# Low-rank projections started with the first rows of x, and the folding of the head weights spread over the rounds of batches 3 to 8

## The chip, the cores and the metric

One core of a Trainium2 chip runs the whole kernel. The metric is device time in microseconds (us) of one execution, as a median over runs. The engines are named as in the profile: PE is TensorE (matrix products and transposes), PEld its weight load, DVE is VectorE, ACT is ScalarE, POOL is GpSimd, and SP is SyncE, which issues most of the DMA transfers.

## The reference, cut to what matters

```
B, S, D, DFF = 16, 256, 256, 1024          # batches, tokens, model width
H, QL, KL, NOPE, ROPE = 16, 192, 64, 128, 64
mod = (silu(c) @ wmod).reshape(B, 6, 1, D)
sa, ca, ga, sb, cb, gb = six parts of mod
ga, gb = (2*(g >= 0) - 1) * max(|g|, 0.25)  # of each gate g
h  = layernorm(x) * (1 + ca) + sa
q  = rmsnorm(h @ wq_a.T, q_norm_w) @ wq_b.T       # low rank 192, then 16 heads of 128 + 64
kv = h @ wkv_a.T                                  # 64 latent + 64 rope columns
k_nope, v = split(rmsnorm(kv[:64], kv_norm_w) @ wkv_b.T)
x  = x + ga * (causal softmax attention(q, k with rope, v)) @ wo.T
h  = layernorm(x) * (1 + cb) + sb
x  = x + gb * (h + router-weighted gelu FFN(h))
```

## The kernel before, in words

The kernel is written with its instruction order by hand, one stream for each engine, and semaphores between them. It has an early part, an attention part and a feed-forward part. Streams pass from a stage to the next through semaphores that `leave` raises and `enter` waits for.

The early part has two stages.

**The setup stage** loads the weights, then x in four pieces (`load_x`, 8 tiles of 128 tokens each). TensorE turns wq_a and wkv_a into `wa_t` (L432 to L434), computes the modulation rows, and then folds the weights of the heads, so that attention need not expand the latent for every head: it turns wo (L459, 32 transposes, eight groups of four), and for each of eight pairs of heads multiplies wkv_b's value half with wo (L472, the *output fold*, kept as `wout_hi` and `wout_lo`) and wq_b with wkv_b's key half (L479 to L482, the *query fold*, kept as `wq_hi`, `wq_lo` and a mixed tile). ScalarE and VectorE copy each result out of PSUM (L1138, L1142, L1145, L1146; L800, L804). Here `key_t` and `qn_t` are also the places in which wo, wq_b and wmod wait. VectorE computes the gates with `gate_sign` and the row modulations, which are stored to DRAM as `mod_rows`.

**The projection stage** goes over the 16 batches. For batch b: VectorE makes the statistics (`bn_stats`, in blocks of 8 tiles) and normalises two tiles (`normed`); TensorE turns them (`turn_x`, L498); ScalarE applies shift and scale (`modulated`, L1159); TensorE multiplies them with `wa_t` (`project_x`, L509, eight instructions a batch in the trace); ScalarE squares and sums (`squares`, L1169, L1170); GpSimd makes the reciprocal root (`rms`, L1405, L1407, L1411); VectorE scales the rows and multiplies with the rope tables (`rows`, L839 to L844); GpSimd completes the keys (`finish_keys`, L1416, L1422); TensorE turns queries and keys (`turn_rows`, L520 to L522); ScalarE keeps them in `qn_t` and `key_t` (`keep_rows`, L1176 to L1178). Each engine handles in one round parts of several batches: TensorE turns x of b + 2, projects b + 1 and turns rows of b - 1.

Attention starts when all streams have left this stage. Its code and that of the feed-forward part, L558 and on for TensorE, are the same in both kernels but for line numbers and two waits for the mask and rope tables.

Of the kernel before, what the change touches and what calls it, by code (L numbers as in the profile page):

```python
# [26 lines left out]
F32 = mybir.dt.float32  # L27
F32R = mybir.dt.float32r
# [3 lines left out]
P = 128  # L32
# [14 lines left out]
SWAP16 = [(i + 16) % 32 for i in range(32)]  # L47
RUNS = [(half, g) for g in range(2) for half in range(2)]


def adaln_layer(nc, x, wq_a, q_norm_w, wq_b, wkv_a, kv_norm_w, wkv_b, wo, router_w, router_b,
# [3 lines left out]
    with ExitStack() as ctx:  # L55
# [7 lines left out]
        bank = [ctx.enter_context(nc.psum_tensor(f"bank{i}", [P, 512], F32)) for i in range(8)]  # L63
# [19 lines left out]
        mod_h = sb("mod_h", [P, 2, 2 * D])  # L83
        mod_g = sb("mod_g", [P, 2, D])
# [9 lines left out]
        gate_a = sb("gate_a", [P, D])  # L94
# [8 lines left out]

        h2 = sb("h2", [P, 2, NT * D])
# [15 lines left out]
        inv_n = sb("inv_n", [P, 2 * NT], F32, a_ctx)  # L120
# [5 lines left out]
        w_ctx = ExitStack()  # L126
        wa_t = sb("wa_t", [P, KD * WA], F32, w_ctx)


        s_ctx = ExitStack()  # L130
        wqa_nat = sb("wqa_nat", [P, 2, D], F32, s_ctx)
        wkva_nat = sb("wkva_nat", [P, D], F32, s_ctx)
        c_nat = h2[0:B, :, :].rearrange("p s (a d) -> p (s a) d", a=2)
        silu = sb("silu", [B, D], F32, s_ctx)
        silu_t = sb("silu_t", [P, KD * B], F32, s_ctx)
        mod_nat = sb("mod_nat", [B, 6 * D], F32, s_ctx)
# [3 lines left out]
        qw = sb("qw", [P, 2], F32, s_ctx)  # L140
        kw_row = sb("kw_row", [P, KL], F32, s_ctx)
        wkv_nat = sb("wkv_nat", [P, NH * 2, KL], F32, s_ctx)
        wo_t = sb("wo_t", [P, NH, D], F32, s_ctx)

        wqn_nat = qn_t0[:, 0:NH * QL].rearrange("p (h r) -> p h r", h=NH)
        wqp_nat = lat[:, 0:NP * QL].rearrange("p (h r) -> p h r", h=NP)
        wo_nat = key_t[:, :].rearrange("p (t n) -> p t n", t=2)
        wmod_nat = qn_t1[:, 0:KD * 6 * D].rearrange("p (k n) -> p k n", k=KD)
        s_ctx.close()


        p_ctx = ExitStack()
        xhat = sb("xhat", [P, 2, NT * D], F32, p_ctx)
        mod_col = sb("mod_col", [P, 2, 4], F32, p_ctx)
        h_t = sb("h_t", [P, 2, KD * S], F32, p_ctx)
        sq_junk = sb("sq_junk", [P, 2, NT, QL + KL], F32, p_ctx)
        sumsq = sb("sumsq", [P, 2, 2 * NT], F32, p_ctx)
        rms_mid = sb("rms_mid", [P, 2, 2 * NT], F32, p_ctx)
        rms_var = sb("rms_var", [P, 2, 2 * NT], F32, p_ctx)
        rms_r = sb("rms_r", [P, 2, 2 * NT], F32, p_ctx)  # L160
        qn = sb("qn", [P, 2, NT * QL], F32, p_ctx)
        keys = sb("keys", [P, 2, NT * P], F32, p_ctx)
        kr_cos = sb("kr_cos", [P, 2, NT * DR], F32, p_ctx)
        kr_sin = sb("kr_sin", [P, 2, NT * DR], F32, p_ctx)
        p_ctx.close()
        w_ctx.close()
# [36 lines left out]
        ld_ident = sem("ld_ident")  # L203
        ld_small = sem("ld_small")
        ld_first = sem("ld_first")
        ld_mod = sem("ld_mod")
        ld_wo = sem("ld_wo")
        ld_heads = sem("ld_heads")
        ld_x = [sem(f"ld_x{n}") for n in range(4)]
        mod_stored = sem("mod_stored")  # L210
        ld_c = sem("ld_c")
        ld_kwr = sem("ld_kwr")
        kv_scaled = sem("kv_scaled")
        ld_kv = sem("ld_kv")
        exp_c = sem("exp_c")
        vec_step = sem("vec_step")
        pool_step = sem("pool_step")
        silu_done = sem("silu_done")
        s_wa_t = sem("s_wa_t")
        s_wa_sb = sem("s_wa_sb")  # L220
        s_silu_t = sem("s_silu_t")
        s_silu_sb = sem("s_silu_sb")
# [3 lines left out]
        s_modt = sem("s_modt")  # L226
        mod_t_done = sem("mod_t_done")
# [13 lines left out]
        p_mod = sem("p_mod")  # L241
# [6 lines left out]
        p_t = sem("p_t")  # L248
        p_kept = sem("p_kept")
# [69 lines left out]

        def last_batches(b, n):  # L320

            return isinstance(b, int) and b + n >= B
# [5 lines left out]
        def _(sp):  # L328
# [6 lines left out]
            x_tiles = x_sb[:, :].rearrange("p (n d) -> p n d", d=D)  # L335

            def load_x(i):
                n = B * NT // 4
                sp.dma_start(x_tiles[:, n * i:n * i + n, :], x_rows[:, n * i:n * i + n, :]).then_inc(ld_x[i], 16)
# [12 lines left out]
            for i in range(4):  # L352
                load_x(i)
# [8 lines left out]
            leave(sp, "sync")  # L362
            leave(sp, "sync")


# [51 lines left out]
        def _(pe):  # L417
# [18 lines left out]
            for k in range(KD):  # L436
                last = nc.tensor.transpose(bank[2][:, k * B:k * B + B], silu[:, k * P:k * P + P], ident[0:B, 0:B])
# [1165 lines left out]
```

## Time and profile before

| what | value |
|---|---|
| median of 3 runs | 947.01 us (945.81 to 947.40) |
| the profiled execution | 946.95 us |
| its span | 945.2 us |
| busy: PE | 895.1 us (95%) |
| busy: PEld | 801.1 us (85%) |
| busy: DVE | 634.4 us (67%) |
| busy: ACT | 627.5 us (66%) |
| busy: POOL | 683.8 us (72%) |

The span runs from the first to the last instruction of the profiled execution. Busy times are sums over it. A busy PE says nothing of the clock at which it ran, which stands beside it in the windows (PEclk: 1.00 is the upper level of 2.4 GHz, 0.50 the lower, 1.2 GHz). The early part fills the first 139.7 us.

### The profile page before, as it was taken

Reading aid. Unit: us, or ns where it says so; the run is one execution under the profiler, and the core shown is the slowest. Engines: PE = TensorE matmul, PEld = TensorE weight load, DVE = VectorE, ACT = ScalarE, POOL = GpSimd, SP = SyncE. Lnnn points to the kernel's source line nnn. Section 1 sums busy time; section 2 is a strip of 40 time slices with the busy share of each in tenths; the row PEclk is TensorE's granted clock in tenths of the full one; section 3 lists DMA queues with packets and bytes.
Section 4 is the critical chain, followed back from the end, with each engine's and each line's share of the span. In section 5 each row is a group of like instructions: output and inputs, shape, how many; then the busy total and the mean of one; then the engine's idle time right before and its main releaser. Section 6 shows DMA issues by size and latency. Waiting matters only on the chain.

```text
span 945.2 us, 24251 instructions
## 1 busy us (share of the span) xinstructions
PE 895.1 (95%) x6920; PEld 801.1 (85%) x6920; DVE 634.4 (67%) x2752; ACT 627.5 (66%) x2110; POOL 683.8 (72%) x896
## 2 busy tenths in 40 slices
PE   4888878999999999999999999999999899999996
PEld 1545647889999998999999899999988799999996
DVE  2268745666766766767667667667677688888874
ACT  1336765777777777778777777777776655555553
POOL 2006646888888889888888888888888466666663
PEclk9559988999999999999999999999999999999999
DMA  8900000000000000000000000000002112212111
GB/s 277 256 0 1 1 18 22 2 8 0 6 6 0 6 0 6 6 0 6 6 0 6 6 0 6 0 5 6 0 6 76 43 29 56 55 55 55 55 44 40
DMA packets 23534, 27.61 MB, mean 29 GB/s; under 512 B 2016, under 2 KB 20528, under 8 KB 23248
## 3 DMA queue, kind: packets, MB, share of 16 engines
q1 hardware_dynamic: 22656, 26.68, 9.9%
q10 hardware_dynamic: 816, 0.54, 0.2%
q0 software_dynamic: 32, 0.03, 0.1%
q8 instruction: 13, 0.21, 0.1%
q14 instruction: 17, 0.14, 0.0%
HBM read 22.99 MB, written 4.26 MB: 29 GB/s over the span
## 4 chain that ended last, share of the span: by engine, by line
PE 84%; POOL 4%; DVE 4%; issue 3%; SPq 2%; ACT 1%; DMA 1%; POOLq 0%; DVEq 0%; ACTq 0%
PE bank L579 17%; PE bank L605 9%; PE bank L423 9%; PE bank L425 9%; PE bank L424 9%; PE bank L590 8%; PE bank L558 3%; PE bank L559 3%; PE bank L564 3%; PE bank L565 3%; PE bank L560 3%; PE bank L509 1%; SPq L344 1%; PE bank L479 1%; SPq L351 1%
## 5 line engine op out<-in xcount | busy, mean ns | idle before, releaser
L1470 POOL TENSOR_TENSOR probs<-probs,row_inv 128x256 f32<-128x256 f32 (+1 forms) x256 | 210.0, 842 | 38.8 <-DVE row_inv L923 31.0
L1241 ACT ACTIVATE probs<-scored,row_min 128x128 f32<-128x128 f32 (+1 forms) x512 | 226.1, 444 | 1.5 <-DVE row_min L897 0.4
L895 DVE CUSTOM_DVE_ANT_0 scored<-bank,mask_pad 128x128 f32<-128x128 f32 x256 | 73.2, 286 | 119.8 <-issue 108.6
L1251 ACT ACTIVATE pt<-bank 128x384 f32<-128x384 f32 x128 | 63.1, 493 | 123.8 <-PE bank L590 123.8
L579 PE MATMUL bank<-key_t,query 128*128 (+2 forms) x512 | 109.3, 336 | 1.2 <-POOL query L1460 1.2
L1455 POOL TENSOR_TENSOR pe_rot<-pe_rot,rope 128x256 f32<-128x256 f32 x128 | 96.1, 751 | 19.3 <-DVE pe_rot L908 15.2
L1458 POOL TENSOR_TENSOR query<-pe_rot,pe_cos 64x256 f32<-64x256 f32 x128 | 92.8, 725 | 23.4 <-ACT query L1231 17.8
L897 DVE CUSTOM_DVE_ANT_0 scored<-bank,mask_pad 128x256 f32<-128x256 f32 x256 | 107.4, 419 | 0.0
L590 PE MATMUL bank<-ident,probs 128*128 128x128 f32 x768 | 105.3, 273 | 1.6 <-DVE pt L916 1.0
L579 PE MATMUL bank<-key_sw,query 128*128 (+2 forms) x512 | 105.4, 329 | 0.0
L590 PEld LDWEIGHTS bank<-ident,probs 128*128 128x128 f32 x768 | 90.3, 140 | 17.5 <-POOL probs L1470 5.5
L1460 POOL TENSOR_TENSOR query<-pe_rot,pe_cos 64x256 f32<-64x256 f32 x128 | 93.7, 732 | 10.0
L1241 ACT ACTIVATION_READ_ACCUMULATOR probs<-scored,row_min 128x1 f32 x512 | 96.5, 188 | 0.0
L907 DVE TENSOR_TENSOR pe_cos<-bank,rope 128x256 f32<-128x256 f32 x128 | 54.3, 425 | 53.6 <-PE bank L565 50.8
L605 PE MATMUL bank<-pt,lat_now 128*64 128x256 f32 (+1 forms) x1024 | 90.3, 329 | 0.0
L558 PE MATMUL bank<-q_hi,wq_hi 128*128 128x256 f32 x256 | 83.9, 328 | 4.4 <-ACT q_hi L1213 2.3
L579 PEld LDWEIGHTS bank<-key_sw,query 128*128 128x128 f32 x512 | 77.8, 192 | 6.7
L605 PEld LDWEIGHTS bank<-pt,lat_now 128*64 128x64 f32 x1024 | 64.0, 137 | 22.8
L579 PEld LDWEIGHTS bank<-key_t,query 128*128 128x128 f32 x512 | 69.2, 193 | 7.6 <-issue 5.3
L423 PE MATMUL bank<-wq_hl,act_hi 128*128 128x256 f32 x256 | 73.4, 287 | 1.2 <-DVE act_lo L1027 1.1
L1027 DVE TENSOR_TENSOR act_lo<-act_full,act_hi 128x512 fp32r<-128x512 f32 x64 | 60.0, 939 | 21.4 <-ACT act_full L1343 21.2
L423 PE MATMUL bank<-wout_hi,o_hi 128*128 128x256 f32 x256 | 72.3, 283 | 1.7 <-DVE o_lo L927 1.6
(170 smaller groups left out, 2770.1 us busy)
## 6 DMA issues: line engine op xcount, KB each, us to landing
x_sb<-in_L_attn_hidden_states SPq DMA_DIRECT2D x4, 1024.0 KB, 12.8
mod_h<-mod_rows SPq DMA_DIRECT2D x16, 256.0 KB, 3.5
out_x<-f_out SPq DMA_DIRECT2D x16, 256.0 KB, 2.1
key_t<-in_L_attn_wo SPq DMA_DIRECT2D x1, 2048.0 KB, 17.5
mod_g<-mod_rows SPq DMA_DIRECT2D x16, 128.0 KB, 2.9
gate_a<-mod_rows SPq DMA_DIRECT2D x16, 128.0 KB, 2.9
qn_t<-in_L_ffn_w SPq DMA_DIRECT2D x2, 1024.0 KB, 7.7
qn_t<-in_L_wmod SPq DMA_DIRECT2D x1, 1536.0 KB, 9.5
```

Source lines behind the costliest of these rows:

```text
L423: mm(out_ap, lh, rh, start=start, stop=False, **kw)
L424: mm(out_ap, ll, rh, start=False, stop=False, **kw)
L558: mm(dst[tile], wq_hi0[:, w[tile]], q_hi0[:, :], start=(tile == 0), stop=False, skip_group_check=True)
L579: last = mm(bank[1 + j][:, q0:q0 + n], query[:, p % 2, j * S + q0:j * S + q0 + P], key, start=(q0 == 0), stop=True, skip_group_check=True)
L590: last = nc.tensor.transpose(bank[3 + j][:, n * P:n * P + P], probs[:, p % 2, j, n * P:n * P + P], ident[:, :])
L605: last = mm(bank[5 + i // 2][64 * j:64 * j + 64, (i % 2) * S + S - n:(i % 2) * S + S], lat_now[:, k * KL:k * KL + KL], pt[:, i, j, c0:c0 + ...
L897: v.tensor_tensor_reduce(out=o[:, P:SCORE], in0=s[:, P:SCORE], in1=mask_pad[:, :], scale=-SCALE, scalar=3.0e38, op0=ALU.add, op1=ALU.min, ...
L1241: last = a(probs[:, p % 2, j, c], scored[:, p % 2, j, c], ACT.Exp, scale=-1.0, bias=row_min[:, p % 2, n:n + 1], accum_out=row_sum[:, p % 2 ...
L1455: g.tensor_tensor(pe_rot[:, p % 2, :], pe_rot[:, p % 2, :], rope[:, S:2 * S], ALU.mult).then_inc(pool_step, 1)
L1458: g.tensor_tensor(query[0:64, p % 2, S:2 * S], pe_rot[0:64, p % 2, :], pe_cos[0:64, p % 2, :], ALU.add).then_inc(pool_step, 1)
L1460: g.tensor_tensor(query[64:128, p % 2, 0:S], pe_rot[64:128, p % 2, :], pe_cos[64:128, p % 2, :], ALU.add).then_inc(a_query, 1)
L1470: last = g.tensor_tensor(part, part, inv[:, :, t:t + 1].broadcast_to([P, 2, n]), ALU.mult)
```

## The change: what it does

Both stages of the early part become one, without a barrier in it, and its loops are written out batch by batch.

- **Loads.** x comes in five pieces of 4, 4, 8, 8 and 8 tiles (`GROUPS`). The first two pieces go right behind the first third of wmod (shift and scale of the first norm); then wo in two transfers, wkv_b, the third piece, wq_b, the rest of x, and mask, rope and small tables. The other two thirds of wmod are loaded after the eighth query fold, into the place of wq_b.
- **First shift and scale.** TensorE makes them in turned form at once (wmod is the stationary operand, 16 columns for the batches), in place of rows that are turned; silu is computed on the turned c. The copies to `mod_col` are gone.
- **Folds.** The 24 fold steps (for each of eight pairs of heads: turn wo, query fold, output fold) are issued in the rounds b = 3 to 8, four in a round, between the pieces of the projection (`absorbed`), with banks 6 and 7 in turn. TensorE, ScalarE and VectorE have the same four places in their rounds.
- **The projection's round.** `project_x` handles one tile at a call; the queries and the keys are turned by two calls, and until batch 8 they share bank 1, so that the turn of the keys waits for ScalarE's copy of the queries (`p_kq`). `rows` is six operations over both tiles in place of ten. `squares` scales its input, so `rms` is two operations in place of three.
- **GpSimd's order.** `finish_keys(b)` now comes ahead of `rms(b + 1)`. Scaling wkv_b by its norm weight is cut in eight pieces, two behind each of the rounds 1 to 4.
- **Late modulation.** The matmuls for the remaining modulation parts stand at rounds 11 and 13; VectorE's gate operations behind batch 13.
- **Places in SBUF.** Weights that wait for folding lie in the late halves of `qn_t` and `key_t`.

```
+GROUPS = [(0, 4), (4, 8), (8, 16), (16, 24), (24, 32)]
+FIRST, EACH = 3, 4
+DONE = FIRST + 3 * NP // EACH
...
+        def absorbed(b, place):
+
+            k = (b - FIRST) * EACH + place
+            return (k // 3, k % 3, bank[6 + k % 2]) if FIRST <= b < DONE else (0, None, None)
...
-            sp.dma_start(wmod_nat, wmod.rearrange("(k p) n -> p k n", p=P)).then_inc(ld_mod, 16)
+            sp.dma_start(wmod_nat[:, :, :], mod_in[:, :, 0:2 * D]).then_inc(ld_mod, 16)
+            load_x(0)
+            load_x(1)
             heads = wq_b.rearrange("(h d) r -> d h r", d=DN + DR)
-            sp.dma_start(wkv_nat[:, :, :], wkv_b.rearrange("(h d) c -> d h c", d=P)).then_inc(ld_kv, 16)
-            sp.dma_start(wo_nat, wo.rearrange("(t p) n -> p t n", p=P)).then_inc(ld_wo, 16)
-            sp.dma_start(wqn_nat, heads[0:DN, :, :]).then_inc(ld_heads, 16)
+            for t in range(NT):
+                sp.dma_start(wo_nat[t], wo[t * P:t * P + P, :]).then_inc(ld_wo, 16)
+            sp.dma_start(wkv_nat, wkv_b.rearrange("(h d) c -> d h c", d=P)).then_inc(ld_kv, 16)
+            load_x(2)
+            sp.dma_start(wqn_nat[:, :, :], heads[0:DN, :, :]).then_inc(ld_heads, 16)
...
+            load_x(3)
+            load_x(4)
+            sp.dma_start(mask_pad[:, :], mask_in).then_inc(ld_rope, 16)
+            sp.dma_start(rope[:, :], rope_rows).then_inc(ld_rope, 16)
...
+            sp.wait_ge(s_wq, NP)
+            sp.dma_start(wmod_late, mod_in[:, :, 2 * D:6 * D]).then_inc(ld_mod_late, 16)
...
+            for n in range(4):
                 for k in range(KD):
-                    last = mm(bank[5 + n][0:B, :], silu_t[:, k * B:k * B + B], wmod_nat[:, k, n * 512:n * 512 + 512],
+                    last = mm(bank[7][:, n * B:n * B + B], wmod_nat[:, k, n * P:n * P + P], silu_t[:, k * B:k * B + B],
                               start=(k == 0), stop=(k == KD - 1))
...
+            def turn_k(n):
+
+                pe.wait_ge(p_norm, n + 1)
+                if n < DONE - 1:
+                    pe.wait_ge(p_kq, n + 1)
+                else:
+                    pe.wait_ge(s_wq_lo, NP)
+                    pe.wait_ge(p_kk, n)
+                to = bank[1 if n < DONE - 1 else 6]
...
+            turn_x(0)
+            project_x(0, 0)
+            turn_x(1)
+            project_x(0, 1)
+            for b in range(B + 1):
+                if b + 1 < B:
+                    project_x(b + 1, 0)
+                absorb(b, 0)
+                if b + 2 < B:
+                    turn_x(b + 2)
+                absorb(b, 1)
+                if b + 1 < B:
+                    project_x(b + 1, 1)
+                absorb(b, 2)
+                if b >= 1:
+                    turn_q(b - 1)
+                absorb(b, 3)
+                if b >= 1:
+                    turn_k(b - 1)
+                if b in (DONE + 2, DONE + 4):
+                    modulation((b - DONE - 2) // 2)
...
+                for c0, n0, n1 in ((0, 0, P), (S, P, QL)):
+                    v.tensor_tensor(qn[:, s, c0:c0 + NT * (n1 - n0)].rearrange("p (t c) -> p t c", t=NT), src[:, :, n0:n1],
+                                    r[:, :, 0:1].broadcast_to([P, NT, n1 - n0]), ALU.mult)
...
+            for b in range(B):
+                rows(b)
+                absorb(b, 0)
+                absorb(b, 1)
+                if b in (1, 5, 9):
+                    shift(2 + b // 4)
+                if b + 3 < B:
+                    normed(b + 3)
+                absorb(b, 2)
+                absorb(b, 3)
+                if b in (0, 3, 7):
+                    statistics(2 + (b + 1) // 4)
+                if b in (DONE + 2, DONE + 4):
+                    modulation((b - DONE - 2) // 2)
+                if b == DONE + 4:
+                    gates()
...
+            for b in range(B + 1):
+                if b + 1 < B:
+                    squares(b + 1, 0)
+                absorb(b, 0)
+                if b + 2 < B:
+                    modulated(b + 2)
+                absorb(b, 1)
+                if b + 1 < B:
+                    squares(b + 1, 1)
+                absorb(b, 2)
+                if b >= 1:
+                    keep_q(b - 1)
+                absorb(b, 3)
+                if b >= 1:
+                    keep_k(b - 1)
...
+            for b in range(B):
+                finish_keys(b)
+                if b + 1 < B:
+                    rms(b + 1)
+                if b in (0, 3, 7):
+                    token_rstd(2 + (b + 1) // 4)
+                if FIRST - 2 <= b < FIRST - 2 + NP // 2:
+                    for n in range(2):
+                        scale_kv(2 * (b - FIRST + 2) + n)
```

The next two listings are TensorE's order. In the kernel before, the fold of a pair of heads in the setup stage reads as follows, behind all 32 turns of wo (`key_t` is where wo waits, `qn_t` where wq_b waits).

```order
L459 MATMUL bank<-ident,key_t 128x128 x32
L472 MATMUL bank<-wo_t,wkv_nat 64x256 x2
L479 MATMUL bank<-wkv_nat,qn_t 128x64
L480 MATMUL bank<-wkv_nat,qn_t 64x64
L479 MATMUL bank<-wkv_nat,qn_t 128x64
L480 MATMUL bank<-wkv_nat,qn_t 64x64
L481 MATMUL bank<-ident,lat 128x128
L482 MATMUL bank<-ident,lat 64x128
```

In the changed kernel, round b = 3 reads so. L488 is the projection, L475 the turn of x, L527 the turn of wo, L540 to L543 the query fold, L550 the output fold, L502 and L503 the turn of the queries, L515 that of the keys (`qn_t` is where wo waits now, `key_t` where wkv_b waits).

```order
L488 MATMUL bank<-wa_t,h_t 128x320 x2
L527 MATMUL bank<-ident,qn_t 128x128 x4
L475 MATMUL bank<-ident,xhat 128x128 x4
L540 MATMUL bank<-key_t,wqn_nat 128x64
L541 MATMUL bank<-key_t,wqn_nat 64x64
...
L543 MATMUL bank<-ident,wqp_nat 64x128
L488 MATMUL bank<-wa_t,h_t 128x320 x2
L550 MATMUL bank<-wo_t,key_t 64x256 x2
L502 MATMUL bank<-ident,qn 128x128 x2
L503 MATMUL bank<-ident,qn 128x128
L527 MATMUL bank<-ident,qn_t 128x128 x4
L515 MATMUL bank<-ident,keys 128x128 x2
```

What stood in one block ahead of the first projection now stands in pieces between a batch's own passes, and the next pair's turn of wo between the queries' and the keys' turns.

On GpSimd, the kernel before has in the projection stage the root of batch b + 1 ahead of the keys of batch b.

```order
L1405 TENSOR_TENSOR rms_mid<-sumsq,inv_n 128x4
L1407 TENSOR_TENSOR rms_var<-rms_mid,rms_eps 128x4
L1411 TENSOR_TENSOR rms_r<-rms_var,half_neg 128x4
L1416 COPY lat<-keys 128x128
L1422 TENSOR_TENSOR keys<-kr_cos,kr_sin 128x2x2x16 x2
```

In the changed kernel its rounds 1 to 4 read so, and the later rounds the same without the last row.

```order
L1461 COPY lat<-keys 128x128
L1466 TENSOR_TENSOR keys<-kr_cos,kr_sin 128x2x2x16 x2
L1452 TENSOR_TENSOR rms_var<-sumsq,rms_eps 128x4
L1455 TENSOR_TENSOR rms_r<-rms_var,half_neg 128x4
L1445 TENSOR_TENSOR key_t<-key_t,kw_row 128x256 x2
```

The keys of a batch and the root of the next have changed places, and the scaling of wkv_b (in `key_t`) follows in some rounds.

## Rows read from the trace of the kernel before

**Rows 1.** Windows by stage: us, busy of each engine (count), PEclk, DMA share, GB/s

```profile
32.40:62.40 30.00, 29.88 (x112) 16.93 (x112) 13.49 (x36) 8.92 (x23) 1.67 (x1) 0.50 0.44 139
72.00:132.00 60.00, 52.14 (x262) 36.95 (x261) 43.92 (x220) 41.93 (x196) 36.80 (x90) 1.00 0.00 1
139.70:945.20 805.50, 788.05 (x6464) 733.50 (x6464) 560.64 (x2441) 563.99 (x1866) 634.94 (x784) 0.99 0.07 19
```

**Rows 2.** Chain of waits ahead of attention: start, us, what

```profile
24.68 7.72 DMA lat<-in_L_attn_wq_b
...
54.87 1.05 PE bank L472 x4
...
58.60 1.05 PE bank L472 x4
...
68.40 4.35 PE bank L509 x8
...
121.50 2.19 PE bank L509 x8
...
139.39 0.27 ACT key_t L1178
```

**Rows 3.** Timeline of one batch, by engine: start, us, operation

```profile
121.34 2.34 PE L509 MATMUL bank<-wa_t,h_t 128*128 128x320 f32 x8
124.96 2.34 PE L509 MATMUL bank<-wa_t,h_t 128*128 128x320 f32 x8
...
125.22 0.20 POOL L1407 TENSOR_TENSOR rms_var<-rms_mid,rms_eps 128x4 f32<-128x4 f32 x1
125.50 1.02 POOL L1411 TENSOR_TENSOR rms_r<-rms_var,half_neg 128x4 f32<-128x4 f32 x1
126.47 0.29 POOL L1416 COPY lat<-keys 128x128 f32<-128x128 f32 x1
126.72 0.60 POOL L1422 TENSOR_TENSOR keys<-kr_cos,kr_sin 128x64 f32<-128x64 f32 x2
...
126.55 0.42 DVE L839 TENSOR_SCALAR qn<-bank,rms_r 128x192 f32<-128x192 f32 x1 [1.78 <-POOL rms_r L1411]
128.15 0.18 DVE L844 TENSOR_TENSOR kr_sin<-bank,rope_tok 128x32 f32<-128x32 f32 x1
...
124.23 0.33 ACT L1169 ACTIVATE sq_junk<-bank 128x192 f32<-128x192 f32 x1
```

**Rows 4.** Windows of the first loads, columns as in rows 1

```profile
0.00:8.00 8.00, 0.00 (x0) 0.00 (x0) 2.44 (x3) 1.70 (x2) 1.26 (x11) 1.00 0.60 150
8.00:12.00 4.00, 2.38 (x8) 1.29 (x8) 0.19 (x1) 0.87 (x2) 0.00 (x0) 1.00 1.02 393
```

**Rows 5.** Timeline, a block of statistics on VectorE

```profile
79.90 2.70 DVE L749 BATCH_NORM_STATS2 bn_raw<-x_sb 128x6 f32<-128x256 f32 x8
```

**Rows 6.** Groups by line, 0 to 140 us: count | busy, mean ns | idle before, releaser

```profile
L1138 ACT ACTIVATE wo_t<-bank 128x512 f32<-128x512 f32 x8 | 4.7, 597 | 13.7 <-PE bank L459 13.7
L1145 ACT ACTIVATE wq_hi<-bank,qw 128x256 fp32r<-128x256 f32 x8 | 3.8, 474 | 18.2 <-PE bank L482 18.2
...
L804 DVE SCALAR_TENSOR_TENSOR wq_lo<-bank,qw,wq_hi 128x256 fp32r<-128x256 f32 x8 | 3.9, 482 | 15.1 <-ACT wq_hl L1146 15.1
```

**Rows 7.** Windows on the clock and the gates, columns as in rows 1

```profile
24.75:27.75 3.00, 3.00 (x15) 2.44 (x15) 1.13 (x4) 2.05 (x4) 0.00 (x0) 0.50 1.14 224
28.00:28.75 0.75, 0.75 (x6) 0.42 (x4) 0.00 (x0) 0.58 (x2) 0.00 (x0) 1.00 1.13 161
132.00:134.00 2.00, 0.00 (x0) 0.00 (x0) 0.27 (x1) 0.83 (x4) 1.72 (x5) 0.94 0.00 0
139.75:150.75 11.00, 8.03 (x32) 7.41 (x33) 3.51 (x17) 4.51 (x15) 4.12 (x6) 0.50 0.29 86
23.00:25.90 2.90, 2.65 (x18) 2.16 (x17) 2.81 (x11) 1.89 (x4) 0.00 (x0) 0.77 1.10 326
```

**Rows 8.** DMA issues: operation, count, KB each, us to landing

```profile
mod_rows<-mod_out SPq DMA_DIRECT2D x1, 64.0 KB, 6.5
```

More of the change, by code:

```diff
@@ L60, in sem @@
             return ctx.enter_context(nc.semaphore(name))
-        bank = [ctx.enter_context(nc.psum_tensor(f"bank{i}", [P, 512], F32)) for i in range(8)]
+        banks = ctx.enter_context(nc.psum_tensor("bank", [P, 8, 512], F32))
+        bank = [banks[:, i, :] for i in range(8)]
         x_sb = sb("x_sb", [P, B * NT * D])
@@ L425, in three, with later @@
                 return mm(out_ap, lh, rl, start=False, stop=stop, **kw)
+            def later(b, n):
+                return not isinstance(b, int) or b >= n
             pe.wait_ge(ld_ident, 16)
+            pe.wait_ge(ld_c, 16)
+            for k in range(KD):
+                last = nc.tensor.transpose(bank[0][:, k * B:k * B + B], c_nat[:, k * P:k * P + P], ident[0:B, 0:B])
+            last.then_inc(s_c_t, 1)
             pe.wait_ge(ld_first, 48)
@@ new lines, in project_x @@
+            def project_x(n, t):
+                pe.wait_ge(p_hsb, n + 1)
+                if n < 2:
+                    pe.wait_ge(s_wa_sb, KD)
+                else:
+                    pe.wait_ge(p_rows, n - 1)
+                for k in range(KD):
+                    c0 = k * S + t * P
+                    last = mm(bank[2 + 2 * (n % 2) + t][:, 0:WA], h_t[:, n % 2, c0:c0 + P], wa_t[:, k * WA:k * WA + WA],
+                              start=(k == 0), stop=(k == KD - 1))
+                last.then_inc(p_proj, 1)
@@ new lines, in turn_q @@
+            def turn_q(n):
+                pe.wait_ge(p_rows, n + 1)
+                if n == 0:
+                    pe.wait_ge(s_wa_sb, KD)
+                elif n <= DONE - 1:
+                    pe.wait_ge(p_kk, n)
+                else:
+                    pe.wait_ge(p_kq, n)
+                for t in range(NT):
+                    nc.tensor.transpose(bank[1][:, t * P:t * P + P], qn[:, n % 2, t * P:t * P + P], ident[:, :])
+                nc.tensor.transpose(bank[1][:, S:S + P], qn[:, n % 2, S:NT * QL], ident[:, :]).then_inc(p_tq, 1)
@@ new lines, in head_outputs, with absorb, modulation @@
+                last.then_inc(s_wout, 1)
+            def absorb(b, place):
+                n, kind, to = absorbed(b, place)
+                if kind == 0:
+                    turn_wo(n, to)
+                if kind == 1:
+                    head_queries(n, to)
+                if kind == 2:
+                    head_outputs(n, to)
+            def modulation(n):
+                pe.wait_ge(ld_mod_late, 16)
+                if n == 0:
+                    pe.wait_ge(s_wout_free, NP)
+                else:
+                    pe.wait_ge(s_mod_sb, n)
+                for k in range(KD):
+                    last = mm(bank[7][0:B, :], silu_t[:, k * B:k * B + B], wmod_late[:, k, n * 512:n * 512 + 512],
+                              start=(k == 0), stop=(k == KD - 1))
+                last.then_inc(s_mod, 1)
@@ L513, in turn_rows @@
-            def turn_rows(b, s):
-                pe.wait_ge(p_norm, b + 1)
-                if later(b, 1):
-                    pe.wait_ge(p_kept, b)
-                for t in range(NT):
-                    c0 = t * P
-                    nc.tensor.transpose(bank[6][:, c0:c0 + P], qn[:, s, t * QL:t * QL + P], ident[:, :])
-                    nc.tensor.transpose(bank[6][0:KW1, S + c0:S + c0 + P], qn[:, s, t * QL + P:t * QL + QL], ident[:, :])
-                    last = nc.tensor.transpose(bank[7][:, c0:c0 + P], keys[:, s, t * P:t * P + P], ident[:, :])
-                last.then_inc(p_t, 1)
@@ new lines, in modulated @@
+            def modulated(n):
+                act.wait_ge(p_ht, n + 1)
+                if n == 0:
+                    act.wait_ge(mod_t_done, 1)
+                if n >= 2:
+                    act.wait_ge(p_proj, 2 * (n - 1))
+                for k in range(KD):
+                    last = a(h_t[:, n % 2, k * S:k * S + S], bank[0][:, k * S:k * S + S], ACT.Identity,
+                             bias=mod_t[:, k * B + n:k * B + n + 1], scale=mod_t[:, (2 + k) * B + n:(2 + k) * B + n + 1])
+                last.then_inc(p_hsb, 1)
```

580 lines of the change are left out of this document (241 added, 339 removed).

## The prediction, made before the changed kernel ran

> **What bounds the kernel now.** I read the windows by stage first. From 139.7 us to the end TensorE is busy 788.05 of 805.5 us at a granted clock of 0.99 [rows 1]; none of that code is touched, so the change can only move the moment at which attention begins. The chain of waits shows three things in series ahead of it [rows 2]. First the loads: TensorE begins to fold the head weights when the last rows of wq_b land, at 24.68 + 7.72 = 32.4 us. Then the fold: from 32.4 to 62.4 us TensorE is busy 29.88 of 30 us, at 0.50, its lower level of 1.2 GHz [rows 1]. Then the projection, up to the last key copy at 139.39 + 0.27 = 139.66 us [rows 2], in which no engine is full: TensorE 52.14 of 60 us, the others less [rows 1]. There a batch takes 124.96 - 121.34 = 3.62 us, and the rows of one batch show a ring through ScalarE (squares), GpSimd (rms, keys) and VectorE (rows) [rows 3]. The reader is to see two idle resources: everything but DMA until 32.4 us, and half of TensorE's clock for the 30 us behind it.
>
> **The sum, part by part.** All times are estimates from the rows; they are summed against the profiled execution, 946.95 us with a span of 945.2 (1.75 around it; the median is 947.01, so no correction).
>
> *Loads.* Ahead of the first 4 tiles of x now stand 64 KB of ident, 320 of wq_a and wkv_a, 144 from ScalarE's queue and 512 of wmod; with the tiles, 1.59 MB. Before, 8 us at 150 GB/s brought 1.2 MB and 393 GB/s followed [rows 4], so they land near 9 us; I take 10. Of wq_b, the bytes ahead grow by 0.66 MB (2 MB of x in front, 1 MB of wmod and 0.38 MB of mask and rope behind): at 393 and at 150 GB/s [rows 4] that is 1.7 to 4.4 us, so it lands at 34.1 to 36.8.
>
> *First batches.* TensorE begins on wq_a a little after 8 us, as before [rows 4], and ends at about 10.5. Then come 8 small matmuls for shift and scale, 16 passes with a full weight load each; nothing like it stands in the trace but the query fold, which takes (58.60 - 54.87 - 1.05) / 10 = 0.27 us a pass at the low clock [rows 2]: 4.3 to 5 us, to about 15.4. Statistics of 4 tiles (half of 2.70 [rows 5], and about 1.2 for six small operations, at the 0.20 of rms_var [rows 3]) and a power of 1.02 [rows 3] end before that. Normalising, turning and modulating lead to the first projection at about 19. At 1.2 GHz a projection takes 4.35 us, at 2.4 GHz 2.19 [rows 2]. Before, projections started at 68.40 and the clock was at the upper level from 72.00 on [rows 1, 2]; so here I put the rise near 23 to 24. Batch 0's projection ends at 24.1; its rows are ready 3.4 later (squares 0.66, two of 0.33, rms 1.30, rows 1.3 [rows 3], and a hop), and the round b = 1 starts at 27.6. The statistics of 8 tiles (3.9) stand on VectorE ahead of batch 1's rows: TensorE waits 1.6 for them. The queries and keys share a bank, so in rounds without a fold the turn of the keys waits about 1.1 for ScalarE's copy; a round takes 4.4. Round 3, the first with folds, starts at 38.
>
> *Rounds 3 to 8, the folds.* They leave the 30 us and the wo turns before 32.4, and come in here: per pair 3.73 us at the low clock [rows 2], half of it, 1.87, at the upper, and 4 turns of 0.11; 8 pairs are 18.4 us, 3.1 a round. TensorE's own work of a round is 52.14 / 16.6 batches = 3.15 us [rows 1, 3], so 6.3 is the floor. ScalarE adds 0.60 for wo, 0.95 for the query pair's two copies and at most 0.47 for the output, 2.0 a pair or 2.7 a round, and VectorE three operations of at most 0.48, 1.9 a round [rows 6]. Walked through in program order, the last turn of a round waits for ScalarE's query copy behind all that: 6.75, 7.25 and 7.1 us for the three kinds of round, 42 for six. If the narrow matmuls don't speed up with the clock it is 1.34 x 8 = 11 more, if ScalarE keeps pace 4 less. I take 42: everything timed at both levels halves. Round 9 starts at 80.
>
> *Rounds 9 to 16.* GpSimd now finishes batch b's keys before rms of b + 1. That makes a new ring: rms 1.30 (125.22 to 126.52), rows, keys 0.85 (126.47 to 127.32), rms [rows 3]. Rows were ten operations in 128.33 - 126.55 = 1.78 us; the six double-width ones, by the same slope, 1.3. Ring: 3.6, as before. Round 9's projections end 2.8 after 80; with the squares and batch 9's keys done, batch 10's rms starts at 83.8, and batch 15's five rings later at 102. The two late modulations add TensorE work that lies in the ring's slack; the gate operations, 2.81 us of VectorE in one block [rows 7], stand ahead of batch 14's rows and cost 2.7. From there to the last key copy, rms 1.3, rows 1.3, keys 0.95, turn 0.3 and copies 0.7, to 109.3. The store of mod_rows (6.5 before, on a full queue [rows 8]) starts about 8 us earlier than that, so it hides; uncovered it would cost 1 to 2. For a dozen semaphore hops not counted I add 1.5.
>
> Attention begins at 111 instead of 139.66: 28.7 us less. 946.95 - 28.7 = 918.2; I say 918.
>
> **A rule weighed.** Between 24.75 and 27.75 TensorE did nothing but turn wo, at 0.50; from 28.00 it ran at 1.00, still on turns alone [rows 7]. So turns kept it at work as far as the clock is concerned, and a round of folds with its 14 turns should keep what the projections have won. The Trainium skill, TensorE: Matmul & The Clock Gate, Part 4: PE-mode transpose, says that transpose mode does not count as busy in the same way and that the full clock does not engage for it. By that rule the rounds of folds could fall back; the time is that of the first rival below. The trace of before disagrees with the rule, so I give it little.
>
> **Rivals.**
> *The folds run at 1.2 GHz after all (slower than before).* For it: 30 us of dense folding at 0.50 never raised the clock [rows 1], and it fell when TensorE stood idle from 132 to 134 us: attention then began at 0.50 [rows 7]. A wait of that kind in round 3 would start it. Against: each round now holds two dense projections, and dense projections raised it. Price: a round is then 6.3 + 6.2 + 0.5 = 13 instead of 7; six give +36, 954. Two such rounds give 930; five bring back the old time, and the sixth decides.
>
> *wq_b is late.* In round 3 the first query fold stands at about 40. If the loads land at 43 to 45, because the narrow rows of wkv and wq_b move as slowly as 150 GB/s throughout, the wait is 3 to 5 us and the clock falls for a round: +8 to +11, 926 to 929. Against: even the slow bound above lands at 36.8.
>
> *The rounds end early.* ScalarE's copies hide, and TensorE is still warm when attention starts, where before it ran its first 11 us at 0.50, busy for 8.03 of them [rows 7]: 6 to 10 less, 908 to 912.
>
> *No gain.* The new start must then come at 64 us, as the first projection did (68.40 [rows 2]): only if the first tiles of x, too, waited for the whole queue. Their place in it, third of the large loads, speaks against it.
>
> **How the numbers follow.** As summed, 912 to 924: 0.55. Early: 0.13. wq_b late, or one to three low rounds (924 to 940): 0.20. Nearly all rounds low, slower: 0.07. No gain: 0.05, of which 0.03 within 0.2% (1.9 us; about what a measurement of this kernel can tell from no change). The range 906 to 938 leaves out 0.1 above and a little below. Faster 0.90, same 0.03, slower 0.07.
>
> **What would show it.** Right: TensorE's first projection near 19 us, first query fold near 40, the clock at 1.00 from about 24 to 105, folds at about 0.15 us a pass, rounds of 7 then 3.6 us, GpSimd's rms as what ends VectorE's waits in the late rounds, first attention matmul near 112, and the rest 805 us long. Wrong: a stretch at 0.50 between 38 and 80, TensorE waiting for DMA of wq_b, rounds over 8 us at the full clock, or a last key copy that waits for the store of mod_rows.

## The result and the profile after

The changed kernel takes 922.83 us (median of 4 runs, 921.68 to 923.12) against 946.41 us before on the same chip: a ratio of 0.9752, with a 95% interval of 0.9731 to 0.9773. It is faster by about 24 us, and 4.8 us above the predicted 918, inside the range of 906 to 938.

The windows of the changed kernel, with the columns of [rows 1]:

```profile
36.64:72.84 36.20, 33.94 (x209) 24.09 (x208) 21.59 (x73) 27.04 (x96) 16.69 (x33) 1.00 0.14 43
76.80:80.00 3.20, 0.00 (x0) 0.00 (x0) 3.06 (x16) 0.63 (x4) 1.53 (x1) 0.84 0.00 0
80.00:85.00 5.00, 4.91 (x20) 3.31 (x21) 1.59 (x5) 1.91 (x6) 2.19 (x6) 0.50 0.19 31
88.00:107.00 19.00, 19.00 (x89) 12.18 (x88) 9.53 (x36) 15.01 (x69) 9.92 (x22) 1.00 0.00 0
115.55:921.10 805.55, 788.24 (x6464) 733.46 (x6464) 560.21 (x2441) 563.13 (x1867) 633.99 (x784) 0.99 0.06 19
115.55:126.00 10.45, 7.39 (x29) 6.77 (x30) 3.06 (x13) 3.98 (x14) 3.54 (x5) 0.50 0.27 88
31.50:34.50 3.00, 3.00 (x9) 2.14 (x9) 1.81 (x9) 1.65 (x6) 2.92 (x6) 0.50 1.11 211
```

Read the fifth line first: from the last key copy to the end it is 805.55 us, where [rows 1] show 805.50. So all of the difference lies ahead of attention. The first line holds five rounds of folds, 7.24 us each at the full clock, where [rows 1] show the fold at 0.50. The second and third are what the prediction did not have: 3.2 us in which TensorE does nothing, and 5 us at the low clock behind it.

The timeline of TensorE in the changed kernel shows the first projection, the waits of rounds 1 and 2, the first query fold and the long wait in round 8:

```profile
16.18 2.50 PE L488 MATMUL bank<-wa_t,h_t 128*128 128x320 f32 x4 [1.11 <-ACT h_t L1180]
...
24.87 1.31 PE L488 MATMUL bank<-wa_t,h_t 128*128 128x320 f32 x4 [0.90 <-DVE kr_sin L847]
...
29.21 0.41 PE L515 MATMUL bank<-ident,keys 128*128 128x128 f32 x2 [1.18 <-ACT qn_t L1204]
30.30 1.60 PE L488 MATMUL bank<-wa_t,h_t 128*128 128x320 f32 x4 [0.68 <-DVE kr_sin L847]
...
36.64 1.24 PE L488 MATMUL bank<-wa_t,h_t 128*128 128x320 f32 x4
...
38.59 0.33 PE L540 MATMUL bank<-key_t,wqn_nat 128*128 128x64 f32 x2
...
72.84 1.24 PE L488 MATMUL bank<-wa_t,h_t 128*128 128x320 f32 x4
74.01 0.65 PE L550 MATMUL bank<-wo_t,key_t 128*64 128x256 f32 x4
...
80.06 0.66 PE L540 MATMUL bank<-key_t,wqn_nat 128*128 128x64 f32 x2 [3.29 <-DVE wout_lo L862]
...
83.34 1.12 PE L550 MATMUL bank<-wo_t,key_t 128*64 128x256 f32 x4
...
84.94 1.68 PE L488 MATMUL bank<-wa_t,h_t 128*128 128x320 f32 x4
```

The brackets name what ended a wait. Round 8 begins at 72.84 and round 9 at 84.94: 12.1 us for the one, after five of 7.24. The wait in it is for VectorE, whose own timeline says why (the same kernel; the lines behind the gap are those of the gates):

```profile
74.69 2.71 DVE L800 BATCH_NORM_STATS2 bn_raw<-x_sb 128x6 f32<-128x256 f32 x8
...
78.30 0.62 DVE L842 TENSOR_TENSOR qn<-bank,rms_r 128x256 f32<-128x256 f32 x2
...
79.50 0.42 DVE L862 TENSOR_TENSOR wout_lo<-bank,wout_hi 128x256 fp32r<-128x256 f32 x1
...
90.21 0.62 DVE L842 TENSOR_TENSOR qn<-bank,rms_r 128x256 f32<-128x256 f32 x2 [2.82 <-POOL rms_r L1455]
...
93.87 0.62 DVE L842 TENSOR_TENSOR qn<-bank,rms_r 128x256 f32<-128x256 f32 x2 [1.74 <-POOL rms_r L1455]
...
105.17 0.68 DVE L867 COPY mod_nat<-bank 16x512 f32<-16x512 f32 x1 [2.19 <-PE bank L570]
...
108.59 0.60 DVE L842 TENSOR_TENSOR qn<-bank,rms_r 128x256 f32<-128x256 f32 x2
```

The last block of statistics and its small operations run from 74.69 to 78.4, the rows of batch 8 to 79.5, and only then the copy `wout_lo`, for which TensorE's last query fold waits. It is the copy of the seventh pair's output fold (74.01); the eighth pair's, the last, comes at 83.34. The second point is the 3.66 us between the two lines that wait for `rms_r`: the ring through GpSimd, in which the root of a batch, its rows, its keys and the root of the next batch each wait for the one before. The third is the distance from 105.17 to 108.59: the gate operations stand ahead of the rows of batch 14.

The chain of waits of the changed kernel still ends in the last queries and keys, now at 115.20 + 0.35 = 115.55 where it stood at 139.66 [rows 2]:

```profile
113.38 0.69 PE bank L502 x2
...
115.20 0.35 ACT key_t L1213
```

### The profile page after: what moved, and what is told of

It reads as the page before. It is cut to its first block, busy times and chain, and to the rows that moved or that the text cites. A ratio compares the mean times of both kernels' runs of the same rounds, so it can differ in the third digit from the quotient of the medians.

```text
span 921.1 us, 24054 instructions
## 1 busy us (share of the span) xinstructions
PE 880.0 (96%) x6912; PEld 795.8 (86%) x6912; DVE 623.0 (68%) x2677; ACT 631.1 (69%) x2126; POOL 681.8 (74%) x884
## 4 chain that ended last, share of the span: by engine, by line
PE 81%; DVE 2%; POOL 2%; issue 1%; ACT 1%; DVEq 0%; ACTq 0%; POOLq 0%
PE bank L630 18%; PE bank L437 10%; PE bank L656 10%; PE bank L438 9%; PE bank L439 9%; PE bank L641 9%; PE bank L609 3%; PE bank L615 3%; PE bank L616 3%; PE bank L610 3%; PE bank L611 3%; POOL probs L1509 1%; PE bank L703 1%; POOL query L1499 0%; POOL pe_rot L1494 0%
## 5 line engine op out<-in xcount | busy, mean ns | idle before, releaser
L641 PEld LDWEIGHTS bank<-ident,probs 128*128 128x128 f32 x768 | 90.2, 141 | 17.5 <-POOL probs L1509 5.5
L1065 DVE TENSOR_TENSOR act_lo<-act_full,act_hi 128x512 fp32r<-128x512 f32 x64 | 59.4, 929 | 21.8 <-ACT act_full L1395 21.5
```

What stands on the lines that cost most here:

```text
L641: last = nc.tensor.transpose(bank[3 + j][:, n * P:n * P + P], probs[:, p % 2, j, n * P:n * P + P], ident[:, :])
```

## The experiments

Each is an edit to the changed kernel; "before" ran beside it on the same chip, with medians of 946.4 to 947.1 us. The position of the last key copy is that of the profiled execution.

**The last statistics in round 6** (e1_stats6; GpSimd's root of them moves along):

```
-                if b in (0, 3, 7):
-                    statistics(2 + (b + 1) // 4)
+                if b in (0, 3, 6):
+                    statistics(2 + b // 3)
```

> The changed kernel, with the last block of statistics (8 tiles) and its root moved from round 7 to round 6. Theory (the block on VectorE stands ahead of the last output fold's copy, on which TensorE's last query fold waits 3.29 us, and the clock falls behind that wait): the wait shrinks to about 0.5 us as behind the block in round 3, PEclk stays 1.00 from 38 to 90 us, round 8 takes about 7.3 instead of 12.1 us, round 7 about 0.6 more, the last key copy ends near 111 instead of 115.55, and the time is about 918.5. Rival (round 8 is long for another reason, such as the turn from the shared bank or ScalarE's copies, and the block only stands in its slack): the wait stays at 3 us or more, or a wait of that size appears in round 7; the last key copy stays at 115 or later, 923.

Measured: 918.05 us (ratio to before 0.9694, 0.9677 to 0.971), last key copy at 111.33. Its windows for round 8 and for the five microseconds that were slow:

```profile
73.82:81.14 7.32, 6.50 (x41) 4.34 (x40) 4.31 (x13) 6.09 (x21) 2.12 (x5) 1.00 0.09 17
...
80.00:85.00 5.00, 4.18 (x24) 3.25 (x23) 3.38 (x12) 4.08 (x19) 1.24 (x5) 1.00 0.61 215
```

Round 8 takes 7.3 us at 1.00, round 7 about 0.6 more, as the theory had it. One block of 3.7 us, on an engine that is far from full, cost 4.8 us in round 8 and costs 0.6 in round 7.

**The gate operations in two parts** (e2_gates): those of the first modulation in round 12, the second modulation's copy and gates behind the rows of batch 14.

```
-                if b == DONE + 4:
-                    gates()
+                if b == DONE + 3:
+                    gates(0)
+                if b == DONE + 5:
+                    modulation(1)
+                    gates(1)
```

> The changed kernel, with the gate operations in two parts: those of the first late modulation in VectorE's idle time of round 12, those of the second behind the rows of batch 14. Theory (the block of gate operations stands ahead of batch 14's rows and costs 3.4 us): rows of batch 14 start near 105.3 instead of 108.59, the last key copy ends near 112.2, time about 919.5. Rival (the end of the early part hangs on the store of mod_rows, which now starts later, or on TensorE): the last key copy or the entry to attention moves by less than 1.5 us, 921.5 or more.

Measured: 918.53 us (0.9706, 0.969 to 0.9723), last key copy at 110.95. That is more than expected, but not all of it is the gates: in this profiled execution the clock did not fall near 31 us and stood at 0.50 for a shorter time behind round 8's wait, so that round 9 began at 83.17 instead of 84.94. Counted from there, the rows of batch 14 start 3.4 us earlier and the last key copy ends 2.8 us earlier (27.78 instead of 30.61). The rival, that the store of `mod_rows` or TensorE sets the end, would have left the last key copy within 1.5 us of its place; it is out.

**The first keys in a bank of their own** (e3_keybank): the turn of the keys of batches 0 and 1 goes to bank 6, which is free until round 3.

```
-                to = bank[1 if n < DONE - 1 else 6]
+                to = bank[1 if FIRST - 1 <= n < DONE - 1 else 6]
```

> The changed kernel, with the keys of batches 0 and 1 turned into bank 6, so that their turn doesn't wait for ScalarE's copy of the queries. Theory (the two waits of 1.18 us at 29.2 and 36.4 us and the low clock between 31 and 35 us come from the shared bank): both waits go, the clock stays at the upper level, and the first fold starts at about 34.5 instead of 37.7; time about 3 less, 920. Rival (rounds 1 and 2 are bound by VectorE's rows, which come late behind the statistics): TensorE waits for the rows instead, the first fold starts at 37 or later, 922 to 923.

Measured: 922.79 us (0.9741, 0.9725 to 0.9757), no change. The theory falls and the rival, rows that come late, holds. TensorE's timeline of this kernel:

```profile
28.08 0.38 PE L518 MATMUL bank<-ident,keys 128*128 128x128 f32 x2
30.50 1.61 PE L488 MATMUL bank<-wa_t,h_t 128*128 128x320 f32 x4 [2.04 <-DVE kr_sin L851]
```

The keys no longer wait, but the next projection waits 2.04 us for the rows of batch 1, which stand behind a block of statistics on VectorE (25.29 to 28.9 us in the changed kernel). The clock fell as well, and the first query fold came 0.7 us earlier.

**All folds in one block** (e4_block): the 24 steps follow one another in round 5.

```
-            k = (b - FIRST) * EACH + place
-            return (k // 3, k % 3, bank[6 + k % 2]) if FIRST <= b < DONE else (0, None, None)
+            return [(k // 3, k % 3, bank[6 + k % 2]) for k in range(3 * NP)] if (b, place) == (BLOCK, 3) else []
```

> The changed kernel, with all 24 fold steps in one block in round 5 instead of four in each of rounds 3 to 8; nothing else is moved. Theory (what keeps the clock at its upper level in the folds is the projections between them; a block of folds falls to 0.50 as it stood in the kernel before): the block runs at 0.50 for some 28 to 30 us, the last key copy ends near 119 to 122, time 926 to 930. Rival (a clock once won holds through the folds): the block runs at 1.00, is set by ScalarE's 2.0 us a pair and takes 16 to 19 us; the last key copy ends near 108 to 110, time 915 to 917.

Measured: 940.35 us (0.993, 0.9913 to 0.9946), last key copy at 133.1. The window of the block, and in TensorE's timeline the start of the first four pairs and of what follows the block:

```profile
54.00:86.00 32.00, 26.17 (x106) 16.62 (x104) 8.32 (x18) 10.86 (x24) 0.00 (x0) 0.50 0.00 1
```

```profile
47.93 0.60 PE L526 MATMUL bank<-ident,qn_t 128*128 128x128 f32 x4
...
51.97 0.63 PE L526 MATMUL bank<-ident,qn_t 128*128 128x128 f32 x4 [1.44 <-DVE wq_hl L851]
...
56.36 1.09 PE L526 MATMUL bank<-ident,qn_t 128*128 128x128 f32 x4 [0.97 <-DVE wq_hl L851]
...
61.84 1.09 PE L526 MATMUL bank<-ident,qn_t 128*128 128x128 f32 x4 [0.97 <-DVE wq_hl L851]
...
88.23 0.69 PE L514 MATMUL bank<-ident,keys 128*128 128x128 f32 x2
```

The clock falls in the second pair and stays at 0.50 through the block, as the theory said. The price was 17.5 us instead of the expected 3 to 7, because with the two banks in turn each pair also waits for its own copies: a pair takes 61.84 - 56.36 = 5.48 us, not 3.73 as in the block of [rows 2]. The block lasts from 47.93 to 88.23, 40.3 us, where that of the kernel before took 30 [rows 1]. So this run is not the old block with the new loads; it is slower than that.

**The block with turns in its waits** (e12_block_fill): as the run before, with 12 turns of the identity into an unused bank ahead of each pair.

```
+                    if kind == 0 and n >= 1:
+                        pe.wait_ge(p_hsb, BLOCK + 3)
+                        for j in range(12):
+                            nc.tensor.transpose(bank[0][:, 0:P], ident[:, :], ident[:, :])
```

> As e4_block (all 24 fold steps in one block in round 5), with 12 extra turns of the identity in TensorE's wait of 1.44 us ahead of each pair's turn of wo. Theory (the waits lose the clock in a block of folds, not the narrow products themselves): PEclk stays at 1.00 through the block, a pair takes about 4.04 us as its first one did, the block about 32 instead of 42 us, and the time is 929 to 932. Rival (a block of narrow folds loses the clock with or without waits): PEclk is 0.50 from the second or third pair on, the extra turns then take 2.6 us and lengthen each pair, and the time is 945 or more.

Measured: 931.16 us (0.984, 0.9816 to 0.9864). The window over the block, and the start of the block and of what follows it:

```profile
48.00:80.00 32.00, 32.00 (x232) 23.49 (x230) 11.97 (x31) 14.63 (x39) 3.29 (x7) 1.00 0.01 2
```

```profile
47.74 0.60 PE L526 MATMUL bank<-ident,qn_t 128*128 128x128 f32 x4
...
79.26 0.44 PE L514 MATMUL bank<-ident,keys 128*128 128x128 f32 x2
```

More work on TensorE, and the kernel is 9 us faster than without it: the clock stays at 1.00, a pair takes 4.14 us, and the block 31.5. With the waits filled, the clock holds. That the same products would hold it without any wait and without the turns is not shown by this, since the turns both fill the waits and add work; the block of the kernel before, without waits, did not raise it [rows 1].

**GpSimd's old order** (e5_pool): the root of b + 1 ahead of the keys of b.

```
-                finish_keys(b)
                 if b + 1 < B:
                     rms(b + 1)
+                finish_keys(b)
```

> The changed kernel, with GpSimd's old order: the root of batch b + 1 ahead of the keys of batch b. Theory (the new ring root, rows, keys, root of 3.66 us sets the pace from round 9 on, and the order itself wins nothing or little): the ring loses the keys' 0.95 us, batches follow at TensorE's own 3.1 to 3.2 us, and the end moves earlier by 0 to 3 us, as far as TensorE's two modulations leave room; 920 to 923. Rival (the order protects the turn of the keys in the rounds of folds, where a root waits for late squares): the rounds of folds grow by about 0.7 us each, and the end moves later by 3 us or more, 926 or more.

Measured: 920.12 us (0.972, 0.9704 to 0.9736), last key copy at 113.4. Where no modulation stands between, rows follow at 3.14 us instead of 3.66, and those of batch 15 start 1.19 us behind those of batch 14. VectorE's timeline of this kernel:

```profile
90.39 0.62 DVE L842 TENSOR_TENSOR qn<-bank,rms_r 128x256 f32<-128x256 f32 x2 [2.83 <-POOL rms_r L1455]
...
93.53 0.62 DVE L842 TENSOR_TENSOR qn<-bank,rms_r 128x256 f32<-128x256 f32 x2 [1.22 <-POOL rms_r L1455]
...
108.78 0.60 DVE L842 TENSOR_TENSOR qn<-bank,rms_r 128x256 f32<-128x256 f32 x2
...
109.97 0.60 DVE L842 TENSOR_TENSOR qn<-bank,rms_r 128x256 f32<-128x256 f32 x2
```

The rounds of folds did not grow. Within the change, this part was a loss of about 2 us, and the place of the loss is narrow: the rows of batch 14 start at 108.78, where they start at 108.59 in the changed kernel, because the gate operations stand ahead of them in both. The gain is the shorter step from there to batch 15, 1.19 instead of 3.46 us.

**Rows tile by tile** (e6_rows10): twelve operations of one tile each.

```
-                src = banks[:, 2 + 2 * s:4 + 2 * s, :]
+                for t in range(NT):
+                    src = bank[2 + 2 * s + t]
...
+                    v.tensor_scalar(qn[:, s, t * P:t * P + P], src[:, 0:P], rq, None, ALU.mult)
```

> The changed kernel, with the rows of a batch in twelve operations, one tile each, instead of six over both. Theory (the rows are a link of the ring): rows take about 2.0 instead of 1.3 us, the ring of rounds 9 to 15 grows from 3.66 to about 4.3, five rounds of it make +3 us, 926. Rival (TensorE, busy throughout from 88 to 107 us, sets the pace there and not the ring): the end moves by less than 1 us, 923 to 924.

Measured: 928.73 us (0.9809, 0.9793 to 0.9826). VectorE's timeline of this kernel:

```profile
94.12 0.35 DVE L842 TENSOR_SCALAR qn<-bank,rms_r 128x128 f32<-128x128 f32 x1 [2.17 <-POOL rms_r L1455]
...
98.54 0.35 DVE L842 TENSOR_SCALAR qn<-bank,rms_r 128x128 f32<-128x128 f32 x1 [1.74 <-POOL rms_r L1455]
```

The ring is 4.42 us instead of 3.66: the rows lie on it, and six joined operations in place of twelve won 0.75 us a round there. It is 5.9 us in all by the medians, 6.7 by the last key copy (122.25). From round 9 on it is 2.9, as expected; the rest comes ahead of that, where longer rows were not expected to cost: 1.7 us before round 3, 1.4 in rounds 3 to 7 and 0.75 in round 8, whose wait grew to 4.03 us.

**Turns, or products, in the last waits** (e7_fill_t and e8_fill_m): 56 turns, or 23 products, with the identity in TensorE's waits for the last two batches and up to attention.

```
+            def filler(n):
+
+                pe.wait_ge(p_hsb, B)
+                for j in range(n):
+                    nc.tensor.transpose(bank[0][:, 0:P], ident[:, :], ident[:, :])
```

> The changed kernel, with 56 extra turns of the identity into an unused bank in TensorE's waits from 107.7 to 116.9 us. Theory (the clock falls at about 112 because TensorE waits there, and turns count as work, as they did in the kernel before between 24 and 28.8 us): PEclk stays at 1.00 into attention, the start at the lower level (about 117 to 126 us) goes, time about 4 us less, 919. Rival (turns do not hold the clock): PEclk falls to 0.50 by 113 all the same, 923.

> As the run before, but with 22 extra products with the identity in place of the turns, of about the same length. Theory and rival of that run both expect the clock to stay at 1.00 here and the time near 919; if the clock falls here too, the waits that are left (for the rows and keys of the last batch) are enough to lose it, and neither filler can tell.

Measured: 921.09 us with turns (0.9735, 0.9719 to 0.9752), 919.11 with products (0.972, 0.9703 to 0.9736). The windows around the start of attention, in the changed kernel, with turns, and with products:

```profile
108.00:117.00 9.00, 2.67 (x12) 1.41 (x11) 4.01 (x18) 5.01 (x19) 2.86 (x8) 0.78 0.10 26
117.00:126.00 9.00, 7.32 (x29) 6.67 (x30) 2.45 (x12) 2.56 (x9) 3.54 (x5) 0.50 0.27 85
```

```profile
108.00:117.00 9.00, 7.39 (x59) 6.26 (x57) 3.18 (x12) 4.76 (x15) 2.89 (x9) 1.00 0.30 95
117.00:126.00 9.00, 7.54 (x47) 6.17 (x48) 4.62 (x30) 6.22 (x23) 6.47 (x10) 1.00 0.03 9
```

```profile
108.00:117.00 9.00, 6.96 (x52) 6.03 (x52) 3.21 (x13) 4.44 (x14) 2.87 (x8) 1.00 0.27 78
117.00:126.00 9.00, 7.57 (x40) 6.67 (x41) 4.30 (x28) 5.16 (x18) 5.47 (x8) 0.81 0.08 26
```

With turns the clock stays at 1.00 into attention; from 105.2 to 114.3 us TensorE does nothing but turns there. With products it stays at 1.00 up to attention and falls in it, behind a wait of 1.68 us; with turns the clock survives the same wait. Why is not shown. From the end of the last key copy (113.05 us) it is then 803.25 us to the end of the span, against 805.55 without: a start at the upper level is worth 2.3 us, not the 4 expected. The medians don't order the two fillers, since the two profiled executions and the medians differ by what the clock did earlier.

**The loads in the old order** (e10_loads): x behind wq_b.

```
-            load_x(0)
-            load_x(1)
...
-            load_x(2)
...
-            load_x(3)
-            load_x(4)
+            for i in range(5):
+                load_x(i)
```

> The changed kernel with x loaded behind wq_b again, as in the kernel before, and everything else as changed. Theory (some half of the gain is that projections run while the head weights still load): the first projection starts near 28 to 31 us instead of 16.2, the rounds behind it have no waits for loads, and the last key copy ends 8 to 12 us later: 931 to 935. Rival (the projections of batches 0 to 2 only fill a wait for wq_b that bounds the folds anyway, so that the order of the loads matters little): under 927.

Measured: 941.37 us (0.9952, 0.9934 to 0.997). TensorE's timeline of this kernel:

```profile
33.60 1.11 PE L472 MATMUL bank<-ident,xhat 128*128 128x128 f32 x4 [21.81 <-DVE xhat L823]
35.82 2.50 PE L485 MATMUL bank<-wa_t,h_t 128*128 128x320 f32 x4 [1.11 <-ACT h_t L1177]
```

Nearly all comes later by the same amount: the first projection by 19.6 us, the last key copy by 17.7. I had expected half of that, with the first projection at 28 to 31 us; but the statistics of the first rows of x start only at 29.03.

**The four useful edits together** (e9_all, and e11_all_early with 26 further turns in the waits of rounds 1 and 2):

> The changed kernel with four earlier edits together: the last statistics in round 6, the gate operations in two parts, GpSimd's old order, and extra turns of the identity in TensorE's last waits (27, fewer for batch 14, plus 3 and 16). If the three delays (4.2 us, 2.6 us, 2.2 us by the key copies of the single runs) lie one behind the other in the chain, the last key copy ends near 107 to 109 and the clock stays at 1.00 into attention: 912 to 914. If two of them cover the same time (gates and GpSimd's order both act on rounds 13 to 16), at least 1.5 us less is won: 915 to 917.

> As e9_all, and 26 extra turns in TensorE's waits of rounds 1 and 2. Theory (the clock falls near 31 us in most executions because TensorE waits some 3.7 us between 24 and 31 us, and extra turns hold it): PEclk stays at 1.00 from 24 to 38 us in the profiled execution, the executions spread less, and the median is 0.5 to 1.3 us below e9_all. Rival (the fall has another cause than the waits, or the extra turns delay the projections by as much as they win): no less than e9_all, or more.

Measured: 913.04 us (0.9657, 0.9641 to 0.9673) and 912.28 us (0.9646, 0.9631 to 0.9662). In e9_all the last key copy ends at 108.1, and it beats both kernels: the single gains by the key copies and the warm start, 4.2 + 2.8 + 2.1 + 2.3, make 11.4, and 9.8 are won. The start of round 9 and the last key copy of e9_all:

```profile
80.18 1.24 PE L488 MATMUL bank<-wa_t,h_t 128*128 128x320 f32 x4
...
107.71 0.39 ACT L1227 ACTIVATE key_t<-bank 128x256 f32<-128x256 f32 x1
```

Between them lie 27.9 us; with the gates split alone it is 27.8, with GpSimd's old order alone 28.3, in the changed kernel 30.6. So these two edits shorten the same steps, and the second adds hardly anything to the first; the extra turns hide at most 0.7 us of it (batch 15's rows end at 105.64, their turn starts at 106.33). The time fell where the expectation had put gains that add up, 912 to 914, but in this part its other case holds.

In e11_all_early the clock is at 1.00 from the first rounds on, as the window shows:

```profile
24.00:107.00 83.00, 77.64 (x450) 54.80 (x450) 54.65 (x203) 60.78 (x239) 42.05 (x89) 1.00 0.28 71
```

In e9_all's profiled execution it fell near 29 us, and the last key copy came 0.7 us later. The medians differ by 0.8 us, less than their intervals are wide: the cause is seen in the trace, the gain in time is not settled.

## Why the prediction was right, point by point

- **What bounds it: right.** The part from attention on is unchanged to 0.05 us. How the 24 us divide is shown only in part. Without the new load order the change gains 5 us (e10_loads). With it, but with the folds in a block, it gains 6.5 us (e4_block), and 16 us when turns hold the clock in the block (e12_block_fill). The first of these two blocks is 10 us longer than the old one, the second, at 31.5 us, nearly as long. As an estimate from this, the early rows of x with a block of the old length are worth some 16 us, because projections run while the head weights load, and spreading the folds adds the other 8. The old block itself behind the new loads was not run.
- **Loads and first batches: right in kind, too slow in size.** The first projection came at 16.2 instead of 19. The sum let it wait for the eight small products for shift and scale, to 15.4; they took 3.44 us and ended at 11.8, and it was the chain through the statistics of x, which began at 9.39, that TensorE waited for. Rounds 1 and 2 then took 11.8 instead of 10.4 us, with the clock at 0.50 between 31.5 and 34.5. Round 3 started at 36.6 instead of 38: 1.4 won.
- **Folds in rounds 3 to 7: right.** 7.24 us a round against 7.0, at 1.00 throughout, the query fold 0.14 us a pass (38.59 to 40.02 for ten). The passes of the fold did halve, as the prediction took them to.
- **Round 8: the step that failed.** The prediction walked the rounds through as "6.75, 7.25 and 7.1 us for the three kinds of round, 42 for six". The walk held the folds and the rows, but of VectorE's blocks of statistics only the one in round 0 was counted, not those in rounds 3 and 7. The one in round 3 cost half a microsecond of waiting; that in round 7 stood ahead of the copy of the seventh pair's output fold and made round 8 12.1 us long (7.3 without it, by e1_stats6). With it one of the prediction's signs of being wrong came, "a stretch at 0.50 between 38 and 80", if only at its end: the clock fell at 79 us. The whole error, 115.55 instead of 111, is 5.1 from round 8, 1.2 from rounds 3 to 7, and -1.4 and -0.4 from the parts before and behind.
- **Rounds 9 to 16: right in sum, in part by luck.** From round 9 to the last key copy it took 30.6 us; 31 were predicted, with a ring of 3.66 against 3.6. The gates cost 2.8, against 2.7. But that the two late modulations add "work that lies in the ring's slack" does not hold: TensorE is busy 19.00 of 19 us there, and the gate operations wait for its second modulation until 105.17. From the rows of batch 10 (90.21) to those of batch 15 (112.05) it is 21.8 us, where five rings and the gates make 20.7 in the sum; the 1.5 us that were added for hops covered it. And I took the new order of GpSimd as even, where it costs about 2 us as long as the gates stand in one block.
- **The rule weighed.** Extra turns of the identity, put into waits, kept the clock at 1.00 in e7_fill_t, where TensorE did nothing else for 9 us, and among other work in e11_all_early and e12_block_fill. By the Trainium skill, TensorE: Matmul & The Clock Gate, Part 4: PE-mode transpose, they should not count as busy in the same way; for the fp32 turns here the traces disagree.
- **Rivals.** The folds at 1.2 GHz did happen, for one round and with the cause that the rival named, a wait on TensorE. wq_b was not late: no fold waited for a DMA. "The rounds end early" did not come; the clock was at 0.50 again when attention started, and at the upper level that start is worth 2.3 us and not 6 to 10.

## What to carry to other kernels

When work is spread over rounds, go through the order of every engine that the fold's buffers come back through, and look for the one long block (statistics, gates) that stands ahead of a short copy; an engine that is half idle can still hold up the full one. In round 8 the wait on TensorE was paid twice, once as 3.29 us of waiting and once as the low clock behind it. Moving the block took away both; where a wait can't be moved, turns of the identity kept the clock up. Gains of single edits need not add up: the early loads and the spread folds make 24 us together and, apart, 5 and by the estimate above some 16; the split gates and GpSimd's old order make hardly more than one of them. And when a run is to stand for the old way, check that it is as fast as the old way was; the block of e4_block was not.

## What the runs showed of the hardware that was not expected

The clock fell without any single long wait: in the block of folds of e4_block after waits of 1.19, 1.19 and 1.44 us, and near 31 us in the changed kernel after waits of 0.90, 1.18 and 0.68. Near 31 us it fell in the profiled executions of the changed kernel, e1_stats6, e3_keybank, e4_block, e5_pool, e6_rows10 and e9_all, and did not in those of e2_gates, e7_fill_t, e8_fill_m and e12_block_fill, though TensorE's order up to there is the same in all but e3_keybank. Where it did not fall, round 3 started at 35.5 to 35.8; where it fell, at 36.0 to 37.0 (but for e3_keybank and e6_rows10, whose edits move that start themselves). Times of single runs of these kernels are therefore uncertain by a good microsecond.
